# Four-stage graph network: loads of the last two stages moved into the attention stage's last units, rows kept on the chip, one output unit placed differently

### What is the reference?

```python
x = _layernorm(x + _L0_gnn_ref(x, H, adj, ...))   # hypergraph attention
x = _layernorm(x + _L1_gnn_ref(x, adj, ...))      # 8 heads and an output layer, each:
#   h = x @ W; s = (h @ h.T) * graph; s = where(s == 0, -1e16, s); softmax(s) @ h + b; leaky_relu
x = _layernorm(x + _L2_gnn_ref(x, adj, ...))      # causal steps:
#   v[:, 0] = intervention; 3 times: v = relu([v, adj @ v] @ W1.T + b1) @ W2.T + b2
x = _layernorm(x + _L3_gnn_ref(x, E, adj, ...))   # adaptive Chebyshev:
#   supports I, adj, 2 adj @ adj - I, softmax(relu(E @ E.T)); a weight matrix for each node
#   from E (1024x16) and weights_pool (16, 4, 64, 64); bias E @ bias_pool
```

### Which lines change?

The attention stage's fence now lies in a buffer `scratch` that outlives the stage. After the last mask, SyncE loads into it what the causal stage needs: its weights and x of the first six batches. The transposed adjacency is loaded once, over the place of the graph, for both stages. The causal stage loads the other two batches, and the last stage's weights behind them; it writes its normalised rows straight into the last stage's `g01` instead of storing them. In the last stage ACT makes every other high part of x. In the attention stage the output unit of batch 5 goes from the middle of batch 6 to the end, and the empty place is gone; `h_fold` has three buffers, the sums of an output unit are made in x_rows, and `sq` shares `h_rows`.

```diff
+EARLY = BATCH - 2
+def causal_inputs(scratch):
+    at = [0]
+    def take(count):
+        at[0] += count
+        return scratch[:, at[0] - count:at[0]]
+    w_stage = take(3 * P)[0:C, :].rearrange("c (i n) -> c i n", n=P)
+    b2_row, b1, b2 = take(P), take(1), take(1)
+    x_early = take(NT * EARLY * C).rearrange("p (t b c) -> p t b c", t=NT, b=EARLY)
+    v_early = take(EARLY * C).rearrange("p (b c) -> p b c", b=EARLY)
+    return w_stage, b1, b2, b2_row, x_early, v_early
...
 # attention stage
-                if h == 3 and 1 <= b < BATCH - 1:
+                if h == 3 and 1 <= b < BATCH - 2:
                     units.append((b - 1, "out"))
+        units.append((BATCH - 3, "out"))
         units.append((BATCH - 2, "out"))
-        units.append(None)
         units.append((BATCH - 1, "out"))
...
-                sp.wait_ge(e["g_norm"], 7 * BATCH)
-                for f in range(2):
-                    sp.dma_start(x_out[BATCH - 1]..., y[:, :, f, :]).then_inc(e["g_stored"], 16)
+                sp.wait_ge(e["g_masked"], NT * index(LAST + 1))
...
+                sp.dma_start(matrix[:, :, :].bitcast(F32), adjT_dram.rearrange("(t p) n -> p t n", p=P)).then_inc(e["g_next_loaded"], 16)
+                for b in range(EARLY):
+                    if b == BATCH - 3:
+                        store_out(b)
+                        sp.wait_ge(e["g_stored"], 32 * (b + 1))
+                    sp.dma_start(x_early[:, :, b, :], x_out[b].rearrange("(t p) c -> p t c", p=P)).then_inc(e["g_next_loaded"], 16)
+                    sp.dma_start(v_early[1:P, b, :], x_out[b, 1:P, :]).then_inc(e["g_next_loaded"], 16)
+                for b in range(BATCH - 2, BATCH):
+                    store_out(b)
                 sp.wait_ge(e["g_stored"], 32 * BATCH)
+                sp.wait_ge(e["g_next_loaded"], 16 * (14 + 2 * EARLY))
...
-                        if i == 1 and is_head(u - 2):
+                        if i == (0 if at_once(u - 2) else 1) and is_head(u - 2):
                             fall(u - 2, 0)
                             fall(u - 2, 1)
...
-                        if i == 3 and at_once(u - 2):
+                        if i == 1 and at_once(u - 2):
                             gather(u - 2)
...
 # causal stage
-                pe.wait_ge(e["c_w_loaded"], 16 * 14)
...
+                pe.wait_ge(e["c_w_loaded"], 16 * 2)
                 nc.tensor.matmul(ps_g[1][:, 0:2 * P], w2_rows[:, :], ...)
...
-                pe.wait_ge(e["c_adj_loaded"], 16)
...
+                for k in range(2):
+                    half = slice(k * C, (k + 1) * C)
+                    nc.scalar.dma_start(w2_rows[half, half], io["L2_gnn_W2"]).then_inc(e["c_w_loaded"], 16)
...
-                nc.vector.tensor_tensor(y[p][:, :, :], y[p][:, :, :], rstd[p]..., ALU.mult).then_inc(e["c_y_done"], 1)
+                for k in range(2):
+                    nc.vector.tensor_tensor(g01[:, :, 2 * p + k, 0, :], y[p]...[:, :, k, :], rstd[p]..., ALU.mult).then_inc(e["c_y_done"], 1)
...
 # last stage
-                    nc.gpsimd.tensor_copy(high, x_t).then_inc(e["k_x_high"], 1)
+                    if t % 2:
+                        nc.gpsimd.tensor_copy(high, x_t).then_inc(e["k_x_high_pool"], 1)
...
-                            pe.wait_ge(e["k_adj_loaded"], 16)
-                            pe.wait_ge(e["k_x_loaded"], 16 * NT)
                             pe.wait_ge(e["k_x_rest"], NT)
...
+                for t in range(0, NT, 2):
+                    nc.scalar.activation(by_batch(x_parts[:, t, 0, :]), g01[:, t, :, 0, :], ACT.Copy).then_inc(e["k_x_high"], 1)
```

More of the change, by code:

```diff
@@ L1045, in multi_head_gat @@
         h_rows = sb("g_h_rows", [P, 4, 2, C])
-        h_fold = [sb(f"g_h_fold{k}", [P, HN]) for k in range(2)]
+        h_fold = [sb(f"g_h_fold{k}", [P, HN]) for k in range(3)]
         h_value = sb("g_h_value", [P, BLOCKS, C])
@@ L1079, in real @@
         def real(u):
-            return 0 <= u <= LAST and units[u] is not None
+            return 0 <= u <= LAST
         def index(u):
@@ L1100, in at_once @@
         def at_once(u):
-            return is_head(u) and not real(u + 2)
+            return is_head(u) and u == place(BATCH - 1, HEADS - 1)
         def later(u):
-            return is_head(u) and real(u + 2)
+            return is_head(u) and not at_once(u)
         def joins(u):
@@ L1147, in load_x, with store_out @@
                                      x_in[b].rearrange("(m p) c -> p m c", p=ROWS)).then_inc(e["g_v_loaded"], 16)
+                def store_out(b):
+                    sp.wait_ge(e["g_norm"], 7 * (b + 1))
+                    for f in range(2):
+                        sp.dma_start(x_out[b].rearrange("(f j p) c -> f p j c", f=2, p=P)[f], x_rows[b % 3][:, :, f, :]).then_inc(e["g_stored"], 16)
                 for k in range(2):
@@ L1182, in _ @@
                                      h_dram[b - 1].rearrange("(m p) c -> p m c", p=ROWS)).then_inc(e["g_h_loaded"], 16)
-                    if b >= 2:
-                        sp.wait_ge(e["g_norm"], 7 * (b - 1))
-                        for f in range(2):
-                            sp.dma_start(x_out[b - 2].rearrange("(f j p) c -> f p j c", f=2, p=P)[f], y[:, :, f, :]).then_inc(e["g_stored"], 16)
-                sp.wait_ge(e["g_norm"], 7 * BATCH)
-                for f in range(2):
-                    sp.dma_start(x_out[BATCH - 1].rearrange("(f j p) c -> f p j c", f=2, p=P)[f], y[:, :, f, :]).then_inc(e["g_stored"], 16)
+                    if 2 <= b <= BATCH - 2:
+                        store_out(b - 2)
@@ new lines, in _ @@
+                sp.wait_ge(e["g_masked"], NT * index(LAST + 1))
+                w_stage, b1, b2, b2_row, x_early, v_early = causal_inputs(scratch)
+                for k in range(2):
+                    half = slice(k * C, (k + 1) * C)
+                    for i, src in enumerate((io["L2_gnn_W1"][:, 0:C], io["L2_gnn_W1"][:, C:2 * C], io["L2_gnn_W2"])):
+                        sp.dma_start(w_stage[:, i, half], src).then_inc(e["g_next_loaded"], 16)
+                    sp.dma_start(b1[half, :], io["L2_gnn_b1"].rearrange("(c o) -> c o", o=1)).then_inc(e["g_next_loaded"], 16)
+                    sp.dma_start(b2[half, :], io["L2_gnn_b2"].rearrange("(c o) -> c o", o=1)).then_inc(e["g_next_loaded"], 16)
+                    sp.dma_start(b2_row[:, half], io["L2_gnn_b2"].partition_broadcast(P)).then_inc(e["g_next_loaded"], 16)
@@ L1466, in norm @@
                     b = units[u][0]
+                    rows = x_rows[b % 3][:, :, :, :]
                     if step == 0:
                         pool.wait_ge(e["g_o_leaky"], o + 1)
-                        ins = nc.gpsimd.tensor_tensor(y[:, :, :, :], y[:, :, :, :], x_rows[b % 3][:, :, :, :], ALU.add)
+                        ins = nc.gpsimd.tensor_tensor(rows, y[:, :, :, :], rows, ALU.add)
                     if step == 1:
@@ L1474, in norm @@
                         pool.wait_ge(e["g_norm"], NORM * o + 2)
-                        ins = nc.gpsimd.tensor_tensor(y[:, :, :, :], y[:, :, :, :], spread(mean), ALU.subtract)
+                        ins = nc.gpsimd.tensor_tensor(rows, rows, spread(mean), ALU.subtract)
                     if step == 3:
                         pool.wait_ge(e["g_norm"], NORM * o + 3)
-                        ins = nc.gpsimd.tensor_tensor(sq[:, :, :, :], y[:, :, :, :], y[:, :, :, :], ALU.mult)
+                        pool.wait_ge(e["g_h_stored"], 32 * sum(1 for at in HIDDEN_AT if at <= u + 3))
+                        ins = nc.gpsimd.tensor_tensor(sq[:, :, :, :], rows, rows, ALU.mult)
                     if step == 4:
@@ L1486, in norm @@
                         pool.wait_ge(e["g_norm"], NORM * o + 6)
-                        ins = nc.gpsimd.tensor_tensor(y[:, :, :, :], y[:, :, :, :], spread(rstd), ALU.mult)
+                        ins = nc.gpsimd.tensor_tensor(rows, rows, spread(rstd), ALU.mult)
                     ins.then_inc(e["g_norm"], 1)
@@ L1527, in _ @@
                                 normalise(u, i)
-                        if i == 3 and later(u - 3):
+                        if i == (1 if at_once(u - 2) else 3) and later(u - 3):
                             gather(u - 3)
-                        if i == 3 and at_once(u - 2):
+                        if i == 1 and at_once(u - 2):
                             gather(u - 2)
@@ L1545, in _ @@
                             norm(u - 3, 6)
+                        if i == 6 and is_out(u - 2):
+                            norm(u - 2, 0)
             @block.vector
@@ L1607, in whole @@
                             if i == 1 and is_out(u - 3):
-                                reduce(u - 3, mean, y, 1)
+                                reduce(u - 3, mean, x_rows[units[u - 3][0] % 3], 1)
                             if i == 5 and is_out(u - 3):
@@ L1636, in sb @@
             return ctx.enter_context(nc.sbuf_tensor(name, shape, dt))
[L1638 removed]
+        adjT_short = matrix
         adjT = adjT_short[:, :, :].bitcast(F32)
```

(49 more changed lines are left out.)

88 lines of the change are left out of this document (38 added, 50 removed).

### Where does the old version spend its time?

How to read it: one execution, slowest core, us unless ns; L and a number is a source line. 1 busy time by engine, 2 the same in 40 slices (tenths; PEclk the granted TensorE clock), 3 DMA queues, 4 the chain that set the end, 5 groups by cost and what they waited for, 6 DMA issues and landing times. The chain is left out here.

```text
span 3047.4 us, 62556 instructions
## 1 busy us (share of the span) xinstructions
PE 2499.4 (82%) x25539; PEld 1177.2 (39%) x25539; DVE 2406.8 (79%) x2728; ACT 2004.6 (66%) x2751; POOL 2003.6 (66%) x1473
## 2 busy tenths in 40 slices
PE   5656666656489999999999999999999569599997
PEld 3212121212134444444444444444444357374443
DVE  4899999999489889999899998999899311322998
ACT  3889888888368887878878788787888311221110
POOL 1799898999457888878788787887878422400000
PEclk7668777777689999999999999999999789699999
DMA  6778876788130020020200202002010120500000
GB/s 185 190 203 201 200 191 187 205 201 216 44 78 2 2 37 2 12 31 2 40 2 5 37 2 40 2 2 40 2 23 2 25 90 0 127 1 0 7 7 14
DMA packets 221176, 202.45 MB, mean 66 GB/s; under 512 B 173523, under 2 KB 182995, under 8 KB 220883
## 3 DMA queue, kind: packets, MB, share of 16 engines
q1 hardware_dynamic: 219298, 198.18, 27.5%
q10 hardware_dynamic: 1584, 0.20, 0.0%
HBM read 181.55 MB, written 16.78 MB: 65 GB/s over the span
## 5 line engine op out<-in xcount | busy, mean ns | idle before, releaser
L1569 DVE CUSTOM_DVE_ANT_0 g_tile<-g_ps_s,g_fence 128x1024 f32<-128x1024 f32 x576 | 705.3, 1225 | 161.9 <-PE g_ps_s L1203 91.5
L1581 DVE STREAM_TRANSPOSE g_turned<-g_tile 128x1024 f32<-128x1024 f32 x576 | 714.2, 1240 | 2.0 <-POOL g_tile L1506 1.5
L1360 ACT ACTIVATE g_tile<-g_tile,g_least 128x1024 f32<-128x1024 f32 x576 | 658.6, 1145 | 80.6 <-DVE g_least L1569 80.6
L1506 POOL TENSOR_TENSOR g_tile<-g_tile,g_row_inv 128x1024 f32<-128x1024 f32 x360 | 682.4, 1896 | 28.2
L379 POOL TENSOR_TENSOR h_weighted<-h_elu,h_coef 128x1024 f32<-128x1024 f32 x256 | 602.8, 2364 | 83.9 <-DVE h_elu L983 75.6
L1203 PE MATMUL g_ps_s<-g_x_fold,g_query 64*128 64x512 f32 x2048 | 568.5, 640 | 12.1 <-DVE g_least L1569 11.0
L1235 PE MATMUL g_ps_m<-g_turned,g_x_value 32*64 32x256 f32 x16384 | 525.1, 383 | 20.8 <-issue 18.2
L1500 POOL TENSOR_TENSOR g_row_inv<-g_row_sum,g_minus_one 128x1 f32<-128x1 f32 x576 | 321.6, 559 | 287.1 <-ACT g_tile L1360 285.6
L1235 PEld LDWEIGHTS g_ps_m<-g_turned,g_x_value 32*64 32x64 f32 x16384 | 343.4, 131 | 304.4 <-issue 260.2
L983 DVE SCALAR_TENSOR_TENSOR h_elu<-h_ps_e,h_reluv 128x1024 f32<-128x1024 f32 x256 | 313.0, 1223 | 39.0 <-ACT h_ps_e L783 13.1
L783 ACT ACTIVATE h_ps_e<-h_shifted,h_agg 128x1024 f32<-128x1024 f32 x256 | 285.4, 1115 | 74.8 <-DVE h_elu L983 74.6
(11 more groups left out here) (344 smaller groups left out, 3101.6 us busy)
## 6 DMA issues: line engine op xcount, KB each, us to landing
h_shifted<-h_projected SPq DMA_DIRECT2D x512, 256.0 KB, 4.1
g_x_value<-x SPq DMA_DIRECT2D x32, 256.0 KB, 6.2
g_h_value<-g_hidden SPq DMA_DIRECT2D x32, 256.0 KB, 5.8
h_weighted<-in_adj SPq DMA_DIRECT2D x8, 512.0 KB, 10.1
adjT<-h_adjT SPq DMA_DIRECT2D x8, 512.0 KB, 6.3
g_graph<-in_adj SPq DMA_DIRECT2D x8, 512.0 KB, 7.9
c_adjT<-adjT SPq DMA_DIRECT2D x1, 4096.0 KB, 14.0
k_adjT<-adjT SPq DMA_DIRECT2D x1, 4096.0 KB, 17.5
```

The lines of the kernel that those rows point to most:

```text
L1360: nc.scalar.activation(tile[k][:, :], tile[k][:, :], ACT.Exp, bias=least[k][:, :], scale=-1.0, accum_out=row_sum[k][:, :]).then_inc(e["g_p ...
L1506: nc.gpsimd.tensor_tensor(tile[k][:, :], tile[k][:, :], row_inv[k][:, :].broadcast_to([P, N]), ALU.mult).then_inc(e["g_scaled_pool"], 1)
L1569: nc.vector.tensor_tensor_reduce(out=tile[k][:, :], in0=ps_s[n % 2][:, :], in1=fence[:, i, :], scale=1.0, scalar=-LOWEST, op0=ALU.add, op1 ...
L1581: nc.vector.transpose(turned[index(u) % 2][:, :, i, :], tile[n % SLOTS][:, :].rearrange("p (m n) -> p m n", n=ROWS)).then_inc(e["g_turned" ...
```

### What were the times without the change?

| what | value |
| --- | --- |
| median of three runs | 3047.25 us |
| profiled execution: time, span | 3049.23 us, 3047.4 us |
| PE / DVE / ACT / POOL busy | 82% / 79% / 66% / 66% |
| mask of one score tile on DVE (L1569), mean | 1225 ns |
| transpose of one tile on DVE (L1581), mean | 1240 ns |
| transposed adjacency, issue to landing, causal / last stage | 14.0 / 17.5 us |
| chain that ended last: PE k_ps_a L2100 | 7% of the span |

### What was predicted before the run?

VectorE's masks and transposes, then the last head's serial chain, then waits for loads and stores at stage starts were taken to set the end. Minus 20.3, 5 back, minus 19, plus 6, minus 2.7, minus 6.5: about minus 38, 3009 us, range 2999 to 3019.

### Faster or slower?

The edit saved 0.91% of the run time.

The changed kernel takes 3023.23 us, the median of four runs (3015.2 to 3023.79), against 3047.59 us before (four runs, 3045.24 to 3050.88): a ratio of 0.9909, 95% interval 0.9896 to 0.9923. In the second set of measurements, on another occasion, the same two kernels took 3024.93 and 3051.26 us, ratio 0.9910 (0.9889 to 0.9931). The change saves about 25 us. The profiled execution is the fastest of the four: 3015.2 us, with a span of 3013.4 us where the one before had 3047.4. So its trace shows 34.0 us, of which 5.6 stand already at the attention stage's first mask, ahead of anything that the change touches.

What follows compares the result with a forecast made beforehand.

Steps and rivals of the forecast that it cites:

- The direction: Whole kernel: faster than before, chance 0.97; within 0.2% 0.02; slower 0.01.
- the terms at the stage starts: Causal stage's loads: 4.5 us, minus 19; no store between last two stages: minus 2.7; last stage's start: minus 6.5.
- the rounding of x would be off the path: Last stage: rounding x is shared with ScalarE and off the path, within the term of minus 6.5 us.
- The 4.2 us that the prediction read: Between the last two stages: the last stage was said to begin 4.2 us after the rows are stored.
- The weight products of the last stage: Last stage: the 250 us of the per-node weight products stay.
- The unit out of the middle: Attention stage: moving one output unit from the middle into the empty place removes 20.3 us.
- Filling the empty place: Attention stage's end, 21.8 us from mask end to mask: the serial chain still holds back scores, giving back 5 us.
- The step that failed: Attention stage's end: loads ahead of the last stores, and output units following each other closely, cost plus 6 us.
- the move of the unit, counted at 15 us net: Attention stage: 20.3 us removed by moving the output unit, 5 given back in the empty place.
- The prediction's strongest way to 3055 us: Attention stage's tail serialises: hidden values through the single buffer (10 us twice), stores behind 5.5 MB (25 us); slower 0.01.

### Why was the prediction wrong in size, and right in kind?

**The main cause.** The kernel is faster because the last two stages no longer begin by waiting for their loads, nor the last one for the stores between them. In the causal stage the weight product comes 5.3 us after the start and not 23.6, and the last stage is reached 3.4 us and its bias product another 6.0 us sooner. With these loads moved and the old order of units the kernel took 3029.43 us against 3051.26, 21.8 us less; with the new attention stage alone, its unit moved and its loads left where they were, 3040.82 against 3049.41, 8.6 us less. Both together took 3024.93 and saved 26.3 us, 4 less than the two one by one, which the intervals of 3 to 6 us each allow.

**The direction, and the terms at the stage starts, were right.** Forecast were 19 us at the causal stage's start, 2.7 between the last two stages and 6.5 at the last one's start; the traces show 18.2 (and 1.0 later in the stage), 3.4 and 6.0. That the rounding of x would be off the path held as well: the bias product followed TensorE's own chain. The 4.2 us that the prediction read between the stored rows and the last stage count from the start of the last store's issue. The weight products of the last stage stayed, 384.2 against 383.9 us from the bias product to the end.

**The unit out of the middle was right.** 20.3 us were forecast from the mask and transpose times, 21.1 came. (Eight times 1225 and 1240 ns are 19.7 us; the mask's read of its accumulator, 0.08 us a tile, makes it 20.4.) A unit also has a short stall of its own.

**Filling the empty place cost 6.5 us and not 5,** as the prediction had it in kind: scores wait behind the projection of the query that needs the sum over all heads, 4.4 us at the longest. From the last head's last mask to the last output mask the time went from 63.3 to 69.8 us.

**The step that failed is the end of the attention stage.** The prediction said that loads ahead of the last stores and output units that follow each other closely would cost 6 us together. They cost 16.2: from the last output mask to the causal stage 52.1 us, where it had been 35.9. It counted both delays as one small one. Each alone is larger than that: 9.8 us with the new order and no load, 9.4 us with the loads and the old order, where the last rows came 32.2 us after the last mask as before and the causal stage 13.1 us behind them. Together they are 16.2 and not 19.2, as part of the queue's time passes while the rows are late. In the changed kernel they divide so:

- 9.8 us come from the output units alone, with no load in the queue: the kernel with the new attention stage and without its loads has them in full, 41.9 us from mask to last rows against 32.2. Some 6.1 us of them lie ahead of the last mix. About half of these are the wait for hidden values, since their one buffer is free only when the unit before has been mixed: with a buffer of its own for batch 6 the mix began 9.8 us after the last mask, between the 12.7 of the changed kernel and the 6.6 before. What is left there was a wait for ScalarE's copy of batch 6's rows. The other 3.7 lie between the last mix and the last rows, where POOL must first finish batch 6, whose variance VectorE takes only after batch 7's leaky step. That second part is read from the trace; no run changed that order.
- 6.4 us come from the queue of SyncE. The same buffer wait and the issue of the hidden values hold it until 6.4 us after the end of the last mask, and then the 4 MB adjacency stands ahead of the rows. Either of these taken away alone ends the stage 6 to 7 us sooner: with the buffer of its own the causal stage began 44.9 us after the last mask and the kernel took 3011.47 us against 3024.93 unchanged, more than the end of the stage explains; with the adjacency loaded early it began after 45.7 us and the kernel took 3013.74 us, a ratio of 0.9882 to the kernel before where the changed one has 0.9910. Moving the stores out of the queue to ScalarE hardly helped (50.5 us, 3021.6): the queue was late with its loads, not with its stores.

So the move of the unit, counted at 15 us net, is worth 4.5 us when only the old order is put back (3029.43 against 3024.93), and 8.6 us when the new attention stage stands alone. In that kernel's trace, of the 21.1 us 6.5 go to the filled place and 9.8 to the end, which leaves 4.8. With the loads in place the traces give the move more than the times do, 11.2 us from the fourth head of batch 6 to the causal stage, 3.5 of which are a fall of TensorE's clock in the trace with the old order. So its worth beside the loads is not settled closer than 4 to 11 us; it is below the 15 in each of these.

**The other side.** The prediction's strongest way to 3055 us was each output unit waiting for hidden values through the single buffer, 10 us twice, and the stores queued behind 5.5 MB, 25 us. These are two of the mechanisms that came, at a quarter of the size: the end cost 10.2 us more than the sum had for it, not 45.

**The range was too narrow,** and not by that step alone. The terms of the prediction add up to 37.5 us. With 16.2 in place of 6 they are 27.3, that is 3020 from 3047.25 and already outside the range, whose upper end was 3019; with 6.5 in place of 5 and 21.1 in place of 20.3 besides, 26.6 and 3020.6. Single executions of one kernel lie further apart than the range allowed for: twelve of the kernel before took from 3041.22 to 3057.24 us. The first profiled execution of the changed kernel was 5.6 us ahead at the attention stage's first mask, in stages that the change leaves as they were, and a second one of the same kernel 1.1.

### What carries over to other kernels?

Work moved out of a steady pipeline into an empty place at its end is not free there: count the buffers that two such units share, and in which order each engine's program takes the steps of the one and the other. A queue that waits for a buffer holds all transfers behind it, so when loads for the next stage are put at a stage's end, look at what the queue is doing when the space falls free, put the one large transfer earlier if its place is dead, and let the rows that come last meet an empty queue. Compare distances inside the stage that was changed and not whole spans, where these scatter by more than the effect.

### What did the runs show of the hardware that was not expected?

**A large transfer makes the issue of the next ones slow.** While the 4 MB adjacency moved, 31.8 KB of rows took 8.06 us to issue, and 7.92 to 8.15 in four more traces; in the kernel that loads the adjacency early the same issue took 0.44. The stretches of the changed kernel (windows: us, busy time and instruction count of PE, PEld, DVE, ACT and POOL, granted clock, DMA share, GB/s):

```profile
2398.00:2411.00 13.00, 9.98 (x201) 7.74 (x186) 1.01 (x2) 1.68 (x3) 0.98 (x1) 0.76 0.91 339
2411.00:2421.00 10.00, 0.00 (x0) 0.00 (x0) 1.65 (x3) 0.00 (x0) 7.61 (x9) 0.50 0.47 104
```

339 GB/s while the large transfer runs, 104 GB/s with the rows' 256-byte packets, at half of the DMA engines' time. The Trainium skill's page "DMA: Bandwidth & Descriptors", section "Why a DMA increments its semaphore by 16 and not by 1", says that a transfer over 127 partitions issued by SyncE runs on a single DMA engine, and the loads of rows 1 to 127 have that shape. No run here separates this from the packets' size.

**The granted clock drops for a few microseconds, in some executions and not in others.** TensorE had hardly paused, with small products just before, when in a second profile of the changed kernel the clock fell behind batch 0's output unit (windows of that run):

```profile
1154.00:1156.00 2.00, 2.00 (x19) 1.88 (x18) 1.86 (x4) 0.14 (x1) 1.92 (x3) 1.00 0.00 0
1156.00:1158.00 2.00, 2.00 (x13) 0.61 (x20) 1.30 (x2) 1.91 (x4) 1.90 (x2) 0.59 0.00 0
1158.00:1160.00 2.00, 2.00 (x48) 1.09 (x32) 2.00 (x3) 2.00 (x4) 2.00 (x3) 0.56 0.03 8
1160.00:1164.00 4.00, 4.00 (x73) 1.80 (x72) 3.27 (x6) 2.52 (x5) 3.02 (x4) 1.00 0.00 0
```

0.59 and 0.56 are means of 2.4 GHz and its lower level, 1.2 GHz. In the first profile of the same kernel the same instructions ran at 1.00 throughout, and from that unit's last mask to that of the third head behind it took 65.6 us there and 67.8 us here. In batches 1 to 5 of all eight traces this stretch takes between 65.5 and 67.8 us, and which batches are the longer ones changes: none in the first profile of the changed kernel, 1, 2 and 5 in the second. Those three make 6.0 us, and the first mask (849.4 and 844.8 us) another 4.5, of the 10.2 us by which these two lie apart at the last head. A fall of the same kind, after the same kind of small products, is in the kernel with the loads and the old order of units: 0.54 over 4 us near the stage's end, where the kernel before has 1.00, and the last output unit took 3.5 us longer. The Trainium skill's page "TensorE: Matmul & The Clock Gate", section "What's actually happening", has a clock of two levels, set by how busy the engine has been. The trace shows the levels; what tipped it here, after instructions that were the same, it doesn't show.
